# Sixteen of the first group's 57 maxima units moved into the last two chunks of the QKV projection

**Profile.** How to read it: one execution, slowest core, us unless ns; L and a number is a source line. 1 busy time by engine, 2 the same in 40 slices (tenths; PEclk the granted TensorE clock), 3 DMA queues, 4 the chain that set the end, 5 groups by cost and what they waited for, 6 DMA issues and landing times. The chain is left out here.

```text
span 2110.3 us, 43718 instructions
## 1 busy us (share of the span) xinstructions
PE 2016.3 (96%) x13467; PEld 1312.2 (62%) x13467; DVE 1891.8 (90%) x4307; ACT 1285.0 (61%) x2171; POOL 1034.9 (49%) x1645
## 2 busy tenths in 40 slices
PE   4999999999998999999999999999998899999999
PEld 3888888888883333333333333333336788888888
DVE  7999999998988899998999998999964899999997
ACT  5455555545761777777777777777785345555553
POOL 5888888875654011111111111111111688888885
PEclk9999999999996999999999999999999999999999
DMA  6000000003674444444554444544426000000000
GB/s 218 4 0 0 0 0 0 0 1 122 219 263 133 112 138 121 129 128 134 142 134 126 128 130 133 143 135 123 124 77 200 25 21 20 20 17 18 20 20 26
DMA packets 134836, 184.99 MB, mean 88 GB/s; under 512 B 24928, under 2 KB 76512, under 8 KB 134368
## 3 DMA queue, kind: packets, MB, share of 16 engines
q1 hardware_dynamic: 132000, 182.11, 30.0%
q10 hardware_dynamic: 2688, 1.05, 0.2%
HBM read 113.90 MB, written 85.98 MB: 95 GB/s over the span
## 5 line engine op out<-in xcount | busy, mean ns | idle before, releaser
L1777 POOL TENSOR_SCALAR_AFFINE_SELECT diag_scores<-diag_scores 128x256 f32<-128x256 f32 (+1 forms) x192 | 94.6, 492 | 598.7 <-ACT diag_scores L1740 594.6
L1813 DVE CUSTOM_DVE_ANT_0 gu_ps<-gu_ps,mask_qk 128x256 f32<-128x256 f32 x511 | 291.5, 597 | 71.1 <-PE gu_ps L1600 69.1
L1742 ACT ACTIVATE probs<-hT_ps 128x512 f32<-128x512 f32 (+3 forms) x320 | 273.7, 855 | 127.8 <-PE hT_ps L1622 74.8
L1600 PE MATMUL gu_ps<-k_stack,q_stack 96*128 96x512 bf16 (+3 forms) x994 | 318.1, 348 | 21.4 <-DVE part_max L1813 8.6
L1641 PE MATMUL gu_ps<-probs,v_group 128*17 128x512 f32 (+3 forms) x3072 | 310.0, 490 | 2.5 <-ACT probs L1747 1.3
L926 PE MATMUL gu_ps<-wguT_hi,ffn_xT_hi 128*128 128x512 f32 (+1 forms) x768 | 309.7, 403 | 1.1 <-DVE ffn_xT_lo L695 1.1
L926 PE MATMUL gu_ps<-wguT_hi,ffn_xT_lo 128*128 128x512 f32 (+1 forms) x768 | 289.1, 376 | 0.0
L926 PE MATMUL gu_ps<-wguT_lo,ffn_xT_hi 128*128 128x512 f32 (+1 forms) x768 | 288.5, 376 | 0.0
L1742 ACT ACTIVATE probs<-av_ps 128x512 f32<-128x512 f32 (+3 forms) x320 | 275.2, 860 | 0.5 <-PE av_ps L1622 0.5
L910 ACT ACTIVATE ffn_z<-xs,ffn_shift,ffn_rstd 128x256 f32 (+1 forms) x128 | 76.9, 601 | 323.2 <-POOL ffn_shift L777 323.1
L1600 PEld LDWEIGHTS gu_ps<-k_stack,q_stack 96*128 96x128 bf16 x994 | 91.5, 98 | 290.3 <-DVE part_max L1813 157.4
(11 more groups left out here) (222 smaller groups left out, 4970.0 us busy)
## 6 DMA issues: line engine op xcount, KB each, us to landing
q_stack<-q_parts SPq DMA_DIRECT2D x192, 128.0 KB, 3.4
k_stack<-k_parts SPq DMA_DIRECT2D x192, 128.0 KB, 3.5
o_all<-o_sb SPq DMA_DIRECT2D x64, 256.0 KB
q_parts<-qkv_parts SPq DMA_DIRECT2D x32, 384.0 KB, 2.7
k_parts<-qkv_parts SPq DMA_DIRECT2D x32, 384.0 KB, 2.7
v_ones<-qkv_vst SPq DMA_DIRECT2D x16, 544.0 KB, 4.0
v_group<-v_ones SPq DMA_DIRECT2D x32, 272.0 KB, 4.5
xs<-in_L_attn_x SPq DMA_DIRECT2D x8, 1024.0 KB, 8.7
```

The costliest lines, as they stand in the source:

```text
L1600: mm = T.matmul(out[:, e, :], qs[0:STACK, h0 + e, t * P:(t + 1) * P], ks[0:STACK, h0 + e, c * CHUNK:c * CHUNK + w], start=True, stop=True)
L1742: S.activation(probs[:, pair, i % 2, :, first:w], scores[pair][:, :, first:w], ACT.Exp, scale=DH ** -0.5).then_inc(s[pr], 1)
L1777: G.affine_select(out=block_of, in_=block_of, compare_op=ALU.is_ge, fill=MASKED, base=0, pattern=[[0, 2], [0, count], [1, P]], channel_mul ...
L1813: last = V.tensor_tensor_reduce(out=ps[:, e * w:(e + 1) * w], in0=ps[:, e * w:(e + 1) * w], in1=mask_qk[:, CHUNK - w:CHUNK], scale=1.0, sc ...
```

**Timings so far.**

| | before |
|---|---|
| time, median of 3 runs | 2118.6 us (2117.84 to 2119.02) |
| the profiled execution's own time / its span | 2112.14 us / 2110.3 us |
| PE busy | 2016.3 us (96%) |
| DVE busy | 1891.8 us (90%) |
| ACT busy | 1285.0 us (61%) |
| POOL busy | 1034.9 us (49%) |
| projection block ends, attention block begins | near 646.2 us |

**Reference program.**

```python
x = x + 0.5 * ffn(layernorm(x), w_gate, w_up, w_down)        # fp4 fake-quantized linears
z = layernorm(x)
q, k, v = z @ Wq.T, z @ Wk.T, z @ Wv.T                       # 16 heads of 16
logits = einsum('bhqd,bhkd->bhqk', q, k) * 16 ** -0.5         # causal mask above the diagonal
attn = softmax(logits)                                       # the row's maximum is subtracted first
x = x + (attn @ v) @ Wo.T
x = x + 0.5 * ffn(layernorm(x), w_gate, w_up, w_down)
```

**Change tried.** Units 0 to 15 of group 0 are computed and reduced inside the projection: four in chunk 14 (the last but one) and twelve in chunk 15, two ahead of each q/k or v result. They alternate between two PSUM banks, the first two of `gu_ps`, which hold the z transposes (the last transposes, those of chunk 15, are made and read in chunk 14). A unit waits until the unit before the last one is reduced. On VectorE the two reductions of a place stand ahead of that place's split (`rests`), and those of `v0` and `v1` at the end of the chunk. `part_max` is allocated and cleared earlier; `FIRST` begins with unit 16. The moved functions `max_unit` and `reduce_unit` are otherwise the same.

```diff
@@ qkv_vector @@
             def rests(js):
                 for j in js:
+                    head_reduced(dve, c, f"qk{j}")
                     qkv_part_done(dve, "lo", c - 2, j, 4)
                     qkv_part_done(dve, "hi", c, j, 4)
...
             if has_chunk(c + 2):
                 qkv_normalize(dve, c + 2)
+            for u in range(2):
+                head_reduced(dve, c, f"v{u}")
@@ qkv_project, qkv_tensor @@
             for j in js:
+                head_units(pe, c, f"qk{j}")
                 qkv_part_done(pe, "rest", c - 1, j, 4)
...
             for u in range(2):
+                head_units(pe, c, f"v{u}")
                 qkv_part_done(pe, "v_sb", c - 1, u, 2)
@@ new @@
+        HEAD_PLAN = {(CHUNKS - 2, "v0"): 2, (CHUNKS - 2, "v1"): 2, (CHUNKS - 1, "qk0"): 2, (CHUNKS - 1, "qk1"): 2,
+                     (CHUNKS - 1, "qk2"): 2, (CHUNKS - 1, "qk3"): 2, (CHUNKS - 1, "v0"): 2, (CHUNKS - 1, "v1"): 2}
+        HEAD = sum(HEAD_PLAN.values())
...
+        def head_bank(u):
+            return gu_ps[:, u % 2, :]
+
+        def head_units(pe, c, where):
+
+            for u in head_at.get((c, where), ()):
+                if u == 0:
+                    qkv_done(pe, "zT_lo", CHUNKS - 1)
+                    loaded(pe, 0, 0)
+                once(pe, "reduced", 0, u - 1)
+                max_unit(pe, 0, 0, u, head_bank(u))
+
+        def head_reduced(dve, c, where):
+
+            for u in head_at.get((c, where), ()):
+                reduce_unit(dve, 0, 0, u, head_bank(u))
@@ project_qkv, vector @@
                         V.memset(vst_all[:, :, DH:VCOLS], 1.0).then_inc(s["ones"], 1)
+                        V.memset(part_max[:], MASKED).then_inc(att_sem["cleared"], 1)
+                        dve.wait_ge(att_sem["cleared"], 1)
@@ attention @@
-            FIRST = ([("unit", 0, u) for u in range(NU)] + [("unit", 1, u) for u in range(2)] + [("turn_max", 0)]
+            FIRST = ([("unit", 0, u) for u in range(HEAD, NU)] + [("unit", 1, u) for u in range(2)] + [("turn_max", 0)]
                      + [("unit", 1, u) for u in range(2, EARLY)])
...
-                        V.memset(part_max[:], MASKED).then_inc(s["cleared"], 1)
                         V.memset(o_ps[:, :], 1.0).then_inc(s["cleared"], 1)
```

More of the change, by code:

```diff
@@ L115, in build @@
                    .rearrange("p (k c) -> p k c", k=KD) for r in range(4)]
+        part_max = sb(top, "part_max", [P, GROUP, SEQ_TILES, 2], F32)
         until_qkv = top.enter_context(ExitStack())
@@ L1282, in build, with once @@
                      "scalar": qkv_begin_scalar}
+        UNITS = []
+        for t in range(SEQ_TILES):
+            for c in range(1 + t // 4):
+                w = min(CHUNK, (t + 1) * P - c * CHUNK)
+                per = CHUNK // w
+                UNITS += [(h, per, t, c, w) for h in range(0, GROUP, per)]
+        NU = len(UNITS)
+        def once(eng, name, n, k):
+            value = n + k
+            if isinstance(value, int) and value <= 0:
+                return
+            eng.wait_ge(att_sem[name], value)
@@ new lines, in loaded, with max_unit @@
+        def loaded(eng, b, g):
+            eng.wait_ge(stack_loaded[g % RING], b * (16 * LOADS) + 16 * LOADS)
+        def max_unit(pe, b, g, u, ps):
+            qs, ks, _ = ring[g % RING]
+            h0, per, t, c, w = UNITS[u]
+            out = ps[:, 0:per * w].rearrange("p (h w) -> p h w", h=per)
+            for e in range(per):
+                mm = T.matmul(out[:, e, :], qs[0:STACK, h0 + e, t * P:(t + 1) * P],
+                              ks[0:STACK, h0 + e, c * CHUNK:c * CHUNK + w],
+                              start=True, stop=True)
+            mm.then_inc(att_sem["smax"], 1)
@@ new lines, in reduce_unit @@
+        def reduce_unit(dve, b, g, u, ps):
+            n = b * GROUPS + g
+            h0, per, t, c, w = UNITS[u]
+            if u == 0:
+                once(dve, "mx", n, 0)
+            once(dve, "smax", n * NU, u + 1)
+            if per == GROUP:
+                out = ps[:, :].rearrange("p (h w) -> p h w", h=per)
+                V.tensor_tensor(out, out, mask_qk[:, CHUNK - w:CHUNK].unsqueeze(1)
+                                .broadcast_to([P, per, w]), ALU.add).then_inc(att_sem["masked"], 1)
+                once(dve, "masked", n * 2, t // 4 + 1)
+                last = V.tensor_reduce(part_max[:, :, t, c], out, AX.X, ALU.max)
+            elif c == t // 4:
+                dve.nop(nofuse=True)
+                for e in range(per):
+                    last = V.tensor_tensor_reduce(
+                        out=ps[:, e * w:(e + 1) * w], in0=ps[:, e * w:(e + 1) * w],
+                        in1=mask_qk[:, CHUNK - w:CHUNK], scale=1.0, scalar=MASKED, op0=ALU.add, op1=ALU.max,
+                        accum_out=part_max[:, h0 + e, t, c:c + 1])
+            else:
+                last = V.tensor_reduce(part_max[:, h0:h0 + per, t, c],
+                                       ps[:, 0:per * w].rearrange("p (h w) -> p h w", h=per),
+                                       AX.X, ALU.max)
+            last.then_inc(att_sem["reduced"], 1)
@@ new lines, in build @@
+        HEAD_PLAN = {(CHUNKS - 2, "v0"): 2, (CHUNKS - 2, "v1"): 2, (CHUNKS - 1, "qk0"): 2, (CHUNKS - 1, "qk1"): 2,
+                     (CHUNKS - 1, "qk2"): 2, (CHUNKS - 1, "qk3"): 2, (CHUNKS - 1, "v0"): 2, (CHUNKS - 1, "v1"): 2}
+        HEAD = sum(HEAD_PLAN.values())
+        head_at, seen = {}, 0
+        for where, count in HEAD_PLAN.items():
+            head_at[where] = range(seen, seen + count)
+            seen += count
+        def head_bank(u):
+            return gu_ps[:, u % 2, :]
@@ L1372, in attention @@
             DIAG = [i for i in range(HALF, NS) if on_diag[i]]
[L1375 to L1381, removed]
             MAX_STEP = 5
@@ L1430, in before @@
                 return (b - 1, GROUPS - 1) if b else None
[L1432 to L1437, removed]
             def send_half(sp, b, g, j):
@@ L1509, in attention @@
             with ExitStack() as ctx:
-                part_max = sb(ctx, "part_max", [P, GROUP, SEQ_TILES, 2], F32)
                 row_max = sb(ctx, "row_max", [P, GROUP * SEQ_TILES], F32)
@@ L1565, in _ @@
                             load_out(sp, c)
-                    def loaded(eng, b, g):
-                        eng.wait_ge(stack_loaded[g % RING], b * (16 * LOADS) + 16 * LOADS)
                     @block.tensor
@@ L1592, in bank_free @@
                                 e -= BANKS
[L1594 to L1603, removed]
                         def turn_max(b, g, ps):
@@ L1657, in _ @@
                                     loaded(pe, 0, g)
-                                max_unit(0, g, *which, turn_ps[e % BANKS])
+                                max_unit(pe, 0, g, *which, turn_ps[e % BANKS])
                             else:
@@ L1680, in group @@
                                             bank_free(b, g, at)
-                                            max_unit(*later(b, g, which[0], last), which[1], ps)
+                                            max_unit(pe, *later(b, g, which[0], last), which[1], ps)
                                         elif kind == "turn_max" and later(b, g, 1, last):
@@ L1837, in _ @@
                             if kind == "unit":
-                                reduce_unit(0, g, *which, turn_ps[e % BANKS])
+                                reduce_unit(dve, 0, g, *which, turn_ps[e % BANKS])
                             if (kind, g, *which) == ("unit", 0, NU - 1):
@@ L1851, in group @@
                                 for of, u, ps in units[:1]:
-                                    reduce_unit(*of, u, ps)
+                                    reduce_unit(dve, *of, u, ps)
                                 if i == MAX_STEP + 1 and nxt:
```

**Predicted.** VectorE was taken to pace the start of attention: 11.4 us leave and about 7 us come back at the projection's end, 11.4 - 7.0 = 4.4 us gained, giving 2114.2 us, range 2111.3 to 2118.4 us.

**After the run.** Change in run time: -0.17%.

| | before | with the change |
|---|---|---|
| time, median of 14 runs | 2117.65 us (2114.76 to 2119.55) | 2113.09 us (2108.13 to 2118.42) |
| ratio of the times | 1 | 0.9983, 95% interval 0.9975 to 0.9990 |
| the profiled execution's own time / its span | 2112.14 / 2110.3 us | 2113.86 / 2112.1 us |
| from chunk 14's first split to the first score matmul, profiled | 56.16 us | 50.96 us |

What follows compares the result with a forecast made beforehand.

Steps and rivals of the forecast that it cites:

- What leaves: Start of attention: units 0 to 15 take VectorE 11.2 us; with clearing part_max about 11.4 us leave, nothing overlapping.
- What must come back by the amount of work: Projection's end: 11.2 us of reductions against 8.4 us in three VectorE gaps, so at least some 3 us come back.
- What comes back by order: Chunks 14 and 15: TensorE waits 2 us, then about 1 us each at qk2, qk3, v0, v1; last request 7 us later.
- Which order: Projection's end: two reductions stand ahead of their place's split; TensorE's units two places on wait for reductions in two banks.
- Group 1's load: In attention: requested 7 us later, ending near 666 us instead of by 659 us; wait priced at zero to 1 us.
- The way to a slower kernel: Chunk 15: TensorE's clock falls to 0.50, 11 us or more come back, near 2123 us; slower by over 0.2%: 0.05.
- within 0.2%: Whole kernel's time: chance 0.43 of staying within 0.2%, against 0.52 for faster by over 0.2%.

**Why the prediction was right, and what in it was not.**

The main cause of the result: VectorE's reductions are the path at the start of attention, so taking sixteen units out of it shortens it by 11.4 us, and 6.2 us of that come back at the projection's end, where TensorE sets the pace and now has both to make the units' matmuls and to wait until VectorE has reduced the two PSUM banks that they share. The stretch from chunk 14's first split (VectorE's subtraction that leaves the rest of q or k after its high bf16 part) to the first score of attention was 56.16 us before and 50.96 us with the change; with the sixteen units left out altogether it was 44.84 us. TensorE's last matmul of the projection came 6.7 us later than before: 3.6 us of matmuls, since it came that much later when VectorE reduced only 16 columns of each head, and 3.1 us of waits. The two are not separate bills: with the reductions in full and the units' matmuls cut to 16 columns the stretch was still 50.43 us, as longer waits took the place of the matmuls, and when TensorE then no longer waited for the banks it was 46.73 us.

- What leaves. The prediction took VectorE as the pacer of attention's start and 11.4 us as what leaves. Right: 11.3 us with the units left out, and in every kernel without those units in attention the time from the clearing of the PSUM tile `gu_ps`, at the block's start, to the first score was 27.0 us, against 38.25 us before. The Trainium skill, page "VectorE: DVE Perf Modes", section "The TRN2 errata — SBUF-src ops pay a fixed extra latency per instruction", gives 691 ns for an f32 `tensor_tensor` of 512 elements. The trace agrees with 0.69 us for a split or masking of 512 columns, though here one operand lies in PSUM.
- What must come back by the amount of work. The prediction said at least some 3 us, 11.2 us of reductions against 8.4 us of gaps. With TensorE's waits gone and its unit matmuls cut to 16 columns it was 1.9 us. The prediction left out the two smaller gaps of chunk 15, 0.63 and 0.18 us in the trace: 11.2 - 9.25 = 1.95 us. That this meets 1.9 us so closely is partly chance, as 0.47 us of gap stayed empty in that run and the clearing of `part_max` (0.2 us) had left the place.
- What comes back by order. The prediction stepped through the places and took 2 us of TensorE's waiting in chunk 14 and about 1 us each at qk2, qk3, v0 and v1, 6 us in all. This step was mis-sized: against the kernel with short reductions the waits were 1.5 us in chunk 14, 0.9 us at qk2, 0.8 us at v0 and none at qk3 and v1, 3.1 us in all (the trace's own brackets, from modelled ends, add up to 2.3 us). Against that, the prediction named no term for TensorE's own matmuls, which cost 3.6 us there; how its 6 us of waits became 7 us at the last request it does not say. The two errors nearly cancelled, and that is luck: 7 us forecast, 6.3 us measured at the last request. The price of a wait can't be added to the price of the matmuls in another plan either, since with the matmuls cut to 16 columns the request came only 0.5 us earlier.
- Which order. The prediction blamed that a place's reductions stand ahead of its split on VectorE, and let units wait for reductions two places back. The kernel makes a unit wait for the unit two before it, and that is one place back. The order on VectorE was left alone in all runs, so what it costs isn't shown; in the trace after, VectorE stood idle for 1.08 us before chunk 15's first split, waiting for ScalarE's copy, while the next two units' scores were made (from 644.26 us) and their reductions stood behind that split, and TensorE at qk2 waited for just these two. What was shown is the order on TensorE: with the units behind their result instead of ahead of it, the attention block started 1.9 us earlier with the same work. The waits exist because the kernel rewrites a bank only when it has been reduced. The Trainium skill, page "PSUM — Partial Sum Buffer", section "PSUM bank collisions raise a hardware error", asks for PSUM to be guarded by semaphores by bank and quadrant and not by address. No run here tests that: where the waits for reductions were taken out, TensorE's small matmuls went to a bank that VectorE was not reducing.
- Group 1's load, requested later with the block and priced at zero to 1 us. Right, it cost nothing. TensorE waited 0.55 us for it, in the first row below (timeline of TensorE after), but VectorE had work without a gap until group 0's last reduction ended at 671.17 us, and the transpose of the maxima began at 671.31 us.

```profile
670.18 0.58 PE L1315 MATMUL gu_ps<-k_stack,q_stack 96*128 96x128 bf16 x4 [0.55 <-DMA v_group<-v_ones]
670.56 0.63 PE L1315 MATMUL xd_ps<-k_stack,q_stack 96*128 96x256 bf16 x2
671.31 0.37 PE L1666 MATMUL gu_ps<-ident,row_max 128*32 128x128 f32 x1
```

- The way to a slower kernel, TensorE's clock falling inside chunk 15 as it waits there. It didn't happen. Windows of the kernel after (columns: busy us of PE, PEld, DVE, ACT, POOL, then granted clock, DMA share, GB/s):

```profile
640.00:650.00 10.00, 8.91 (x45) 6.31 (x46) 7.36 (x26) 3.55 (x7) 3.28 (x3) 1.00 0.49 173
650.00:656.00 6.00, 4.92 (x35) 3.75 (x33) 5.40 (x10) 3.00 (x7) 2.29 (x2) 1.00 0.61 214
656.00:657.00 1.00, 0.14 (x1) 0.13 (x2) 0.00 (x0) 0.02 (x1) 0.18 (x1) 1.00 0.38 124
657.00:660.00 3.00, 2.40 (x8) 0.46 (x6) 2.96 (x6) 0.00 (x0) 3.00 (x1) 0.71 1.00 249
```

The granted clock is 1.00 (2.4 GHz) through the chunk, short waits included, and falls only in the attention block, as before.

- The time. 2114.2 us was forecast for 2113.09 us; the sum had 4.4 us of gain, the stretch shows 5.2 us and the medians 4.6 us. By the ratio, 0.17% faster, the result is on the "within 0.2%" side, to which the prediction gave 0.43 and not its 0.52; the interval, 0.10% to 0.25%, leaves both open.

**What to carry to other kernels.**

Work moved into another engine's idle time costs nothing only if no engine that sets the pace there has to wait for it: 3.4 us of reductions put into a gap of 3.62 us gave 2.5 us back, 1.5 us of it as waits and 1.0 us as the units' own matmuls. When two engines hand banks to each other, issue the producer's filler behind its real result, so that the consumer works off the place before while the result is computed; that alone was worth 1.9 us of 6. Price a moved unit on every engine that it touches, its matmuls as well as its reductions, and step through the waits with both in place: with the matmuls all but gone the last request still came 5.8 us late, with short reductions 3.2 us, with both in full 6.3 us, nearer to the larger of the two than to their sum.

**What the runs showed of the hardware that was not expected.**

A busy share of TensorE near 90% did not make it a second wall at the start of attention. In the kernel after, from 660 to 670 us, VectorE is busy for all 10.00 us and TensorE's records cover 9.01 us at a granted clock of 0.50, with 0.61 us for a matmul of 512 columns against about 0.6 us from one reduction to the next. But a record is longer than the step to the next matmul. At the same clock the matmul behind the first score's, of 512 columns and begun at 684.04 us, began 0.43 us later (timeline of TensorE after):

```profile
684.47 0.31 PE L1681 MATMUL hT_ps<-mask_kq,ident_bf 128*128 128x128 bf16 x1
```

The clock fell in the attention block in both kernels, near 646 us before and between 657 and 660 us after, behind an idle time of TensorE of 2.13 and 1.51 us between the blocks, and was back only near 690 us in both; idle times of 0.15 to 0.93 us in chunks 14 and 15 (the brackets above), between dense matmuls, left it at 1.00. Parts of the first feed forward at the low clock made one execution 4.3 us later at the projection than another, nearly as much as the change is worth; for a change of this size the stretch in the trace says more than the whole time of one run.
